# A decoder layer on one core: low halves of expert weights placed singly and in a wait, unread TensorE products, a result table by token, and half of the final sums on TensorE

## The chip, the cores and the metric

The kernel runs on one core of one Trainium2 chip. The metric is the device time of one execution in microseconds. The engines are named as in the profile: PE (TensorE matmul), PEld (its weight loads), DVE (VectorE), ACT (ScalarE), POOL (GpSimd), SP (SyncE, which only issues DMAs here).

## The reference, cut to what matters

A pre-norm decoder layer on 16 sequences of 64 tokens (T = 1024), width D = 256. Self-attention has 32 query heads and 8 key/value heads of 64 with rotary positions and a causal mask. Cross-attention attends over the width (8 heads). The feed-forward part is a shared expert (width 352) and 16 experts (width 176), of which each token takes four. All in float32:

```python
x = x + self_attention(layernorm(x), Wq, Wk, Wv, Wo)
x = x + cross_attention(layernorm(x), ctx, W_q, W_k, W_v, W_o)
xf = layernorm(x).reshape(T, D)
scores = sigmoid(xf @ gate_w.T)
masked = where(group is one of the best 2 of 4, scores + expert_bias, -inf)
idx = top_k(masked, 4)
w = scores[idx] / sum(scores[idx])
y[t] = sum over the 4 experts e of w[t, e] * ((silu(xf[t] @ w1[e]) * (xf[t] @ w3[e])) @ w2[e])
z = (silu(xf @ sw1) * (xf @ sw3)) @ sw2
x = x + y + z
```

## The kernel before

Tokens stand in NT = 8 tiles of 128. Wide products keep float32 accuracy by splitting both operands into a high half, rounded to fp32r, and a low half, the rest: `split3` (L128 to L130) issues hi x hi, lo x hi and hi x lo into one PSUM bank. So each weight and each activation needs a rounded copy (ACT) and a subtraction (DVE), and names with "low" are these subtractions.

`qkv_phase` normalises x, transposes it (L504, 16 transposes in two halves), makes the high and low halves of the result (ACT L432, DVE L464) and projects queries, keys and values; DVE multiplies by cosines and sines (L476), POOL adds the rotated halves (L413, L414). Before that POOL clears three staging tensors (L397, semaphore `s_zero`).

`attention_phase` holds all the rest. Its self-attention and cross-attention are interleaved by a table of steps. Behind the last step every engine has a hand-written tail. PE's tail finishes the cross-attention, transposes the normed rows (`normed_T`) and computes the gate logits (`tile_logits`, `logits_back`). DVE meanwhile makes low halves of weights: `shared_low` for the shared expert (L1311), `weight_low(e)` for expert e (L1320, 1216 columns, or 304 when it is cut in four pieces). Then ACT takes the exponentials (L1099) and DVE computes the denominator (L1397) and the choice of four experts. Counting the rows of each expert gives `inverse`: which of the 4096 (rank, token) pairs each of the 47 blocks of 128 rows holds. From `inverse` come `src_i` (rows to gather, L1466, L1467) and `dst_i` (rows of the result table `rows` in HBM, L1468, L1469). During that, the shared expert's tiles (`z_tile`, first additions L1386) fill the engines.

The block loop runs over NB = 47 blocks. POOL gathers rows (`rows_in`, L941) and scatters results (`rows_out`, L947), alternately in a fixed pattern; PE transposes the rows (L1835), multiplies with up and gate weights, transposes the gated product (L1857) and multiplies with the down weights; ACT does silu (L1128), high halves and the copy to the result buffer (L1139, three buffers in turn); DVE does `gated` (L1493), `h_low` (L1499), `x_low` (L1506), and in the blocks 0 to 11 behind `x_low` one `weight_low` of four pieces.

At the end SP loads the result table, rank by rank (four loads of 1 MB, L880; rank r waits until blocks up to 44 + r are scattered, since the ranks of a token go by expert number), DVE adds each tile and rank with its weight (L1533, 32 operations) and SP stores the output in four parts (L884).

## Time and profile before

| | us |
|---|---|
| median of 3 runs | 461.3 (460.99 to 461.45) |
| the profiled execution | 458.1 |
| its span in the trace | 456.3 |
| PE busy | 388.1 (85% of the span) |
| DVE busy | 346.5 (76%) |
| ACT busy | 195.6 (43%) |
| POOL busy | 212.4 (47%) |

The span runs from the first to the last instruction of the trace; the execution's own time has 1.8 us more around it. The busy shares are averages over stages with different limits: the projections take the first 79 us, self-attention runs to about 240, the cross-attention's tail to 272, routing and the first shared tiles to 303, the last shared tiles to 318, the block loop to 434, and the loads, sums and stores the rest. In the rows below a timeline line gives start, length, engine and source line, what is written and read, and in brackets the idle time before it with its releaser.

### The profile page before, as it was taken

To read this page: it belongs to the slowest core of one execution; us is meant where nothing else is said; L and a number is where in the kernel's file an instruction comes from. 1 tells how busy PE (TensorE), PEld (TensorE's weight loads), DVE (VectorE), ACT (ScalarE), POOL (GpSimd) and SP (SyncE) were. 2 spreads that over 40 slices of the span, in tenths; PEclk is the share of its full clock that TensorE was granted. 3 is DMA by queue.
4 is the path that set the end of the run, shared out by engine and by line. 5 is a ranking of instruction groups with operands and counts; after the bars stand their busy time and mean duration, and the time that the engine had idled before them with its cause. 6 is when DMAs were issued, how large, how long until landed. Compare 5 with 4: busy or idle time off the path is not lost.

```text
span 456.3 us, 8428 instructions
## 1 busy us (share of the span) xinstructions
PE 388.1 (85%) x2515; PEld 340.3 (75%) x2515; DVE 346.5 (76%) x772; ACT 195.6 (43%) x468; POOL 212.4 (47%) x204
## 2 busy tenths in 40 slices
PE   1999999879999999999996585796999999997900
PEld 0788887769989898989884355695888899986800
DVE  5799995987788898888967899967998654343337
ACT  2212233344546464654744352343974555444400
POOL 4199997233323231322402200027887777777520
PEclk9999999999999999999999988989999999999975
DMA  4342212756445252510108160008822333222276
GB/s 149 138 140 69 69 52 46 168 146 138 93 95 117 48 115 59 115 35 0 42 1 316 46 244 22 1 23 290 309 94 94 92 104 91 80 51 78 57 235 225
DMA packets 39715, 48.92 MB, mean 107 GB/s; under 512 B 22172, under 2 KB 30751, under 8 KB 39424
## 3 DMA queue, kind: packets, MB, share of 16 engines
q1 hardware_dynamic: 35168, 38.10, 28.8%
q0 software_dynamic: 4512, 10.37, 7.7%
q8 instruction: 19, 0.31, 0.3%
q14 instruction: 16, 0.13, 0.1%
HBM read 29.57 MB, written 8.26 MB: 83 GB/s over the span
## 4 chain that ended last, share of the span: by engine, by line
PE 46%; DVE 22%; issue 5%; DMA 4%; POOL 3%; ACT 1%; DVEq 0%; SPq 0%; POOLq 0%; ACTq 0%
PE ps_outT L1577 5%; PE ps_scores L1555 5%; PE ps_scores L128 3%; PE ps_scores L129 2%; PE ps_scores L130 2%; PE ps_y L128 2%; PE ps_y L129 2%; PE ps_x_scores L128 2%; PE ps_y L130 2%; DMA ranked_rows<-expert_rows 2%; PE ps_probsT L1565 2%; DVE probabilities L1197 2%; DVE row_max L1193 1%; PE ps_x_scores L129 1%; PE ps_x_scores L130 1%
## 5 line engine op out<-in xcount | busy, mean ns | idle before, releaser
L892 POOL TENSOR_TENSOR probabilities<-probabilities,row_inv 128x512 f32<-128x512 f32 x32 | 34.1, 1065 | 102.7 <-DVE row_inv L1205 102.7
L947 POOL DMA_INDIRECT expert_rows<-rows_out,row_target x47 | 50.1, 1066 | 17.9 <-issue 13.5
L969 ACT ACTIVATE probabilities<-probabilities 128x512 f32<-128x512 f32 x32 | 20.2, 631 | 62.2 <-DVE probabilities L1197 62.2
L128 PE MATMUL ps_y<-wo_hi,out_T_hi 128*128 128x256 f32 x128 | 40.2, 314 | 0.0
L129 PE MATMUL ps_y<-wo_lo,out_T_hi 128*128 128x256 f32 x128 | 36.0, 282 | 0.0
L130 PE MATMUL ps_y<-wo_hi,out_T_lo 128*128 128x256 f32 x128 | 36.0, 281 | 0.0
L1577 PE MATMUL ps_outT<-probs_T,v_blocks 128*128 128x256 f32 x128 | 33.8, 386 | 1.8 <-DVE out_T_lo L1174 1.8
L1555 PEld LDWEIGHTS ps_scores<-k_blocks,q_tile 128*128 128x128 f32 x256 | 33.9, 193 | 1.5
L1555 PE MATMUL ps_scores<-k_blocks,q_tile 128*128 128x128 f32 x256 | 33.7, 275 | 0.0
L1174 DVE TENSOR_TENSOR out_T_lo<-ps_outT,out_T_hi 128x512 fp32r<-128x512 f32 x32 | 22.0, 688 | 14.7 <-ACT out_T_hi L982 14.6
L1193 DVE TENSOR_REDUCE row_max<-ps_scores 128x8 f32<-128x512 f32 x32 | 21.9, 685 | 7.6 <-PE ps_scores L1555 7.3
L128 PEld LDWEIGHTS ps_y<-wo_hi,out_T_hi 128*128 128x128 f32 x128 | 24.3, 190 | 2.7 <-issue 2.3
L941 POOL DMA_INDIRECT first_rows<-token_rows,row_source x6 | 6.4, 1063 | 41.1 <-DVE row_source L1467 39.6
L1577 PEld LDWEIGHTS ps_outT<-probs_T,v_blocks 128*128 128x128 f32 x128 | 21.8, 190 | 5.0 <-issue 2.9
L1320 DVE TENSOR_TENSOR experts<-expert_raw,experts 128x304 fp32r<-128x304 f32 (+1 forms) x52 | 25.1, 538 | 0.0
L476 DVE TENSOR_TENSOR q_tile<-ps_transposed,cos_sin 128x1024 f32<-128x1024 f32 x20 | 23.6, 1215 | 1.8 <-PE ps_transposed L130 1.8
L129 PEld LDWEIGHTS ps_y<-wo_lo,out_T_hi 128*128 128x128 f32 x128 | 24.3, 190 | 0.4
L130 PEld LDWEIGHTS ps_y<-wo_hi,out_T_lo 128*128 128x128 f32 x128 | 24.3, 190 | 0.0
L1197 DVE TENSOR_TENSOR probabilities<-ps_scores,row_max 128x512 f32<-128x512 f32 x32 | 22.1, 691 | 1.1
L1565 PE MATMUL ps_probsT<-ident,probabilities 128*128 128x128 f32 x128 | 19.5, 275 | 2.8 <-POOL probabilities L892 2.6
L1202 DVE TENSOR_REDUCE row_sum<-probabilities 128x8 f32<-128x512 f32 x32 | 21.6, 675 | 0.0
L1506 DVE TENSOR_TENSOR rows_T_lo<-ps_y,rows_T_hi 128x256 fp32r<-128x256 f32 x24 | 10.1, 421 | 14.5 <-ACT rows_T_hi L1123 13.3
(335 smaller groups left out, 1295.5 us busy)
## 6 DMA issues: line engine op xcount, KB each, us to landing
expert_raw<-in_experts SPq DMA_DIRECT2D x16, 608.0 KB, 7.1
q_tile<-q_rotated SPq DMA_DIRECT2D x64, 128.0 KB, 2.4
ranked_rows<-expert_rows SPq DMA_DIRECT2D x4, 1024.0 KB, 6.9
w_raw<-in_wqk SPq DMA_DIRECT2D x10, 256.0 KB, 2.7
wo_raw<-in_wo SPq DMA_DIRECT2D x2, 1024.0 KB, 5.1
k_blocks<-k_rotated SPq DMA_DIRECT2D x64, 32.0 KB, 1.9
v_blocks<-v SPq DMA_DIRECT2D x32, 64.0 KB, 2.2
x<-in_x SPq DMA_DIRECT2D x4, 256.0 KB, 3.5
```

What stands on the lines that cost most here:

```text
L128: pe.matmul(out, w[0][w_sl], x[0][x_sl], start=first, stop=False)
L129: pe.matmul(out, w[0][w_sl], x[1][x_sl], start=False, stop=False)
L130: return pe.matmul(out, w[1][w_sl], x[0][x_sl], start=False, stop=last)
L476: last = nc.vector.tensor_tensor(pr[a].rearrange("p m (b s) -> p m b s", s=SEQ), bc(ps[:, a, :].rearrange("p (b s) -> p b s", s=SEQ), 1, 2 ...
L892: nc.gpsimd.tensor_tensor(e, e, bc(ri[:, q % 4, :], 2, SEQ), ALU.mult).then_inc(s_norm, 1)
L947: nc.gpsimd.indirect_dma_start(out=rows, out_offset=bass.IndirectOffsetOnAxis(ap=dst_i[:, b:b + 1], axis=0), in_=yb[:, b % 3, :], in_offse ...
L1193: nc.vector.tensor_reduce(mx[:, r % 2, :], part, AX.X, ALU.max).then_inc(s_max, 1)
L1197: nc.vector.tensor_tensor(EX[:, r % 4, :, :].rearrange("p x (g s) -> p (x g) s", g=2), part, bc(mx[:, r % 2, :], 2, SEQ), ALU.subtract).th ...
L1320: last = nc.vector.tensor_tensor(com.W[:, lo], com.raw[e][:, j * n:(j + 1) * n], as_f32(com.W[:, hi]), ALU.subtract)
L1555: last = nc.tensor.matmul(ps_s[r % 2][:, x * P:(x + 1) * P], Q[ring][:, gh, m0:m0 + P], KB[ring][:, gh, s, b, :], start=False, stop=x == 3)
L1565: last = nc.tensor.transpose(ps_p[:, x * P:(x + 1) * P], EX[:, q % 4, x, :], ident[:])
L1577: last = nc.tensor.matmul(ps_o[:, x * 2 * P:(x + 1) * 2 * P], VB[ring][:, b, 2 * x + gh, :], PT[:, q % 2, x, :], start=True, stop=True)
```

## The change

- **Start.** PE issues five fp32 products of a cleared tensor (128x512) when the first clearing is done, and one more behind each half of the 16 transposes. Nobody reads them.
- **Cross-attention's tail.** PE issues 23 bf16 products of 128x512 that nobody reads: 3, 3, 4 and 2 among the last cross-attention steps and 4, 4 and 3 among the logits.
- **Weights' low halves.** `weight_low(0)` leaves its place between the two `shared_low`; `weight_low(0)` and `(1)` stand in front of DVE's wait for `inverse`, `(2)`, `(3)` and `(4)` one place later each than `(1)`, `(2)` and `(3)` stood. Experts 5 to 15 become 44 single pieces of 304 columns, one behind `gated`, one behind `h_low`, one behind `x_low`, and a fourth in blocks from 12 on.
- **Result table.** The result of token t and rank r goes to row 4t + r and no longer to 1024r + t; three more DVE operations on 128x48 compute it.
- **Loads.** Rank 0 of all tiles is loaded (1 MB) when 44 blocks are scattered. Ranks 1 to 3 come in four loads of two tiles each (768 KB, 3 KB per row) when all 47 are; the fourth also waits for the first to land.
- **Sums.** Tiles 0, 1, 4 and 6 are summed on DVE (16 operations), tiles 2, 3, 5 and 7 on PE: a product of the identity with x, and one fp32 product of 128x256 per rank with a diagonal matrix of the weights. DVE makes the diagonals in blocks 42 to 45 (four operations of 128x512), ACT copies the four sums. The stores follow as the pairs of tiles are done.

```diff
+            def busy(n):
+                for _ in range(n):
+                    nc.tensor.matmul(ps_v[0][:], k_mem[0][:, 0:P], k_mem[0][:, 0:HALF], start=True, stop=True)
+
+            pe.wait_ge(s_zero, 1)
+            busy(5)
             pe.wait_ge(s_const, 32)
...
                     last.then_inc(s_tr, 1)
+                busy(1)
...
-        YL = com.ranked[:].rearrange("p (k t d) -> p k t d", k=TOPK, t=NT)
+        YL = com.ranked[:].rearrange("p (t k d) -> p t k d", k=TOPK, t=NT)
+        by_token = rows.rearrange("(t p k) d -> p t k d", p=P, k=TOPK)
+        adds, sums_of = (0, 1, 4, 6), (2, 3, 5, 7)
...
+            for j in range(3):
+                sp.wait_ge(b_out[j], 16 * len(range(j, NB - TOPK + 1, 3)))
+            sp.dma_start(YL[:, :, 0, :], by_token[:, :, 0, :]).then_inc(s_yl[0], 16)
+            for j in range(3):
+                sp.wait_ge(b_out[j], 16 * len(range(j, NB, 3)))
+
+            def other_ranks(c):
+                sp.dma_start(YL[:, 2 * c:2 * c + 2, 1:TOPK, :], by_token[:, 2 * c:2 * c + 2, 1:TOPK, :]
+                             ).then_inc(s_yl[1 + c % 3], 16)
...
+            other_ranks(0)
+            other_ranks(1)
+            other_ranks(2)
+            sp.wait_ge(s_yl[1], 16)
+            other_ranks(3)
...
+            for j in range(NT // 2):
+                act.wait_ge(s_ranks, j + 1)
+                nc.scalar.copy(X[:, sums_of[j], :], sums[j]).then_inc(s_copied, 1)
...
             shared_low(0)
-            weight_low(0)
             shared_low(1)
...
             z_tile(3)
+            weight_low(0)
+            weight_low(1)
 
             dve.wait_ge(s_inverse, 1)
...
             then(nc.vector.tensor_scalar(empty[:], inverse, 0.0, float(2 * TOPK * T), ALU.is_equal, ALU.mult))
-            nc.vector.scalar_tensor_tensor(dst_i[:], inverse, 1.0, empty[:], ALU.subtract, ALU.add).then_inc(s_dst, 1)
+            then(nc.vector.tensor_copy(token_f[:, 0, :], src_i[:, 1, :]))
+            then(nc.vector.scalar_tensor_tensor(empty[:], token_f[:, 0, :], TOPK - 1.0 / T, empty[:], ALU.mult, ALU.add))
+            then(nc.vector.tensor_scalar(token_f[:, 1, :], inverse, 1.0, 1.0 / T, ALU.subtract, ALU.mult))
+            nc.vector.tensor_tensor(dst_i[:], token_f[:, 1, :], empty[:], ALU.add).then_inc(s_dst, 1)
             z_tile(4)
...
             for i in range(NB + 1):
                 if i < NB:
                     gated(i)
+                weight_piece()
                 if i >= 1:
                     h_low(i - 1)
+                weight_piece()
                 if i + 2 < NB:
                     x_low(i + 2)
-                if DVE_FIRST + i < E:
-                    weight_low(DVE_FIRST + i, 4)
+                weight_piece()
+                if i >= 12:
+                    weight_piece()
...
+                if 0 <= i - DIAG < NT // 2:
+                    j = i - DIAG
+                    dve.wait_ge(f_down, NT + DIAG - 2)
+                    nc.vector.tensor_tensor(diagonal[:, j, :, :], bc(ident[:], 1, TOPK),
+                                            bc(wk[:, sums_of[j], :], 2, P), ALU.mult)
...
+            def busy(bank, n):
+                for _ in range(n):
+                    nc.tensor.matmul(bank[:], ident_b[:], mask[:].rearrange("p x n -> p (x n)"), start=True, stop=True)
...
             tile_logits(0)
+            busy(ps_xo, 4)
             normed_T(1)
             normed_T(2)
+            busy(ps_xo, 4)
             tile_logits(1)
             logits_back(0)
+            busy(ps_xo, 3)
             tile_logits(2)
...
+            for j in range(NT // 2):
+                nc.tensor.matmul(sums[j], ident[:], X[:, sums_of[j], :], start=True, stop=False)
...
+            pe.wait_ge(s_yl[0], 16)
+            for j in range(NT // 2):
+                weighted(j, 0)
+            pe.wait_ge(s_yl[2], 16)
+            other_ranks(0)
+            other_ranks(1)
+            pe.wait_ge(s_yl[3], 16)
+            other_ranks(2)
+            pe.wait_ge(s_yl[1], 32)
+            other_ranks(3)
```

In the rows of order that follow, the line numbers of the kernel before are those of the profile; the changed kernel's own are some 40 higher. DVE around the gate's denominator (`g_den`), before: the shared expert's low halves with expert 0's between them.

```order
L1311 TENSOR_TENSOR experts<-shared_up_raw,experts 128x1408
L1320 TENSOR_TENSOR experts<-expert_raw_51,experts 128x1216
L1311 TENSOR_TENSOR experts<-shared_down_raw,experts 128x768
L1367 CAST earlier_tokens<-consts 128x128
L1397 TENSOR_SCALAR g_den<-g_exp 128x128
```

DVE at the row numbers (`row_source`, `row_target`) in the changed kernel: experts 0 and 1 stand ahead of them.

```order
L1420 TENSOR_TENSOR gated_T_lo<-ps_x_queries,gated_T_hi 128x384
L1359 TENSOR_TENSOR experts<-expert_raw_51,experts 128x1216
L1359 TENSOR_TENSOR experts<-expert_raw_52,experts 128x1216
L1507 TENSOR_SCALAR row_source<-ps_y 128x48
L1508 TENSOR_SCALAR row_source<-row_source 128x48
L1510 TENSOR_SCALAR row_empty<-ps_y 128x48
L1511 CAST row_token<-row_source 128x48
L1512 SCALAR_TENSOR_TENSOR row_empty<-row_token,row_empty 128x48
L1513 TENSOR_SCALAR row_token<-ps_y 128x48
L1514 TENSOR_TENSOR row_target<-row_token,row_empty 128x48
```

Expert 0's 1216 columns have left the row ahead of the denominator and, with expert 1's, stand where DVE waits for `ps_y`.

DVE in the first blocks of the loop, before (one round of a block is `gated`, `h_low`, `x_low`, pieces):

```order
L1493 TENSOR_TENSOR gated<-ps_x_scores,silu 128x176
L1499 TENSOR_TENSOR gated_T_lo<-ps_probsT,gated_T_hi 128x256
L1506 TENSOR_TENSOR rows_T_lo<-ps_outT,rows_T_hi 128x256
L1320 TENSOR_TENSOR experts<-expert_raw_56,experts 128x304 x4
L1493 TENSOR_TENSOR gated<-ps_scores,silu 128x176
```

The same place in the changed kernel:

```order
L1538 TENSOR_TENSOR gated<-ps_x_scores,silu 128x176
L1359 TENSOR_TENSOR experts<-expert_raw_56,experts 128x304
L1544 TENSOR_TENSOR gated_T_lo<-ps_probsT,gated_T_hi 128x256
L1359 TENSOR_TENSOR experts<-expert_raw_57,experts 128x304
L1551 TENSOR_TENSOR rows_T_lo<-ps_outT,rows_T_hi 128x256
L1359 TENSOR_TENSOR experts<-expert_raw_57,experts 128x304
L1538 TENSOR_TENSOR gated<-ps_scores,silu 128x176
```

A burst of four has become single pieces, three to a round.

PE behind the last block's down product, in the changed kernel (before, nothing follows there):

```order
L1975 MATMUL ps_scores<-x,ident 128x256
L1975 MATMUL ps_x_scores<-x,ident 128x256
L1975 MATMUL ps_outT<-x,ident 128x256
L1975 MATMUL ps_y<-x,ident 128x256
L1979 MATMUL ps_scores<-ranked_rows,weight_diagonals 128x256
L1979 MATMUL ps_x_scores<-ranked_rows,weight_diagonals 128x256
L1979 MATMUL ps_outT<-ranked_rows,weight_diagonals 128x256
L1979 MATMUL ps_y<-ranked_rows,weight_diagonals 128x256
L1979 MATMUL ps_scores<-ranked_rows,weight_diagonals 128x256 x3
L1979 MATMUL ps_x_scores<-ranked_rows,weight_diagonals 128x256 x3
L1979 MATMUL ps_outT<-ranked_rows,weight_diagonals 128x256 x3
L1979 MATMUL ps_y<-ranked_rows,weight_diagonals 128x256 x3
```

Twenty products, of which the last twelve read ranks 1 to 3.

## Rows read from the trace of the kernel before

**Rows 1.** Stretches: PE, PEld, DVE, ACT, POOL busy us (instructions), PE clock, DMA share, GB/s

```profile
19.00:79.00 60.00, 59.34 (x262) 48.81 (x260) 52.52 (x50) 13.96 (x25) 54.54 (x40) 1.00 0.29 87
...
318.00:350.00 32.00, 30.35 (x199) 26.66 (x200) 30.48 (x87) 23.06 (x58) 25.91 (x21) 1.00 0.50 182
350.00:426.00 76.00, 71.72 (x500) 66.06 (x500) 35.98 (x100) 37.62 (x124) 58.27 (x59) 1.00 0.32 86
...
439.00:456.30 17.30, 0.00 (x0) 0.00 (x0) 12.14 (x31) 0.00 (x0) 0.00 (x0) 0.50 0.76 242
```

**Rows 2.** Timeline of PE, transposes and first projection

```profile
10.03 2.21 PE L504 MATMUL ps_transposed<-ident,q_tile 128*128 128x128 f32 x8 [10.03 <-DVE q_tile L228]
...
15.45 0.63 PE L129 MATMUL ps_transposed<-xnT_lo,wv_hi 128*128 128x512 f32 x1
15.88 0.63 PE L130 MATMUL ps_transposed<-xnT_hi,wv_lo 128*128 128x512 f32 x1
...
19.23 0.40 PE L129 MATMUL ps_transposed<-xnT_lo,wv_hi 128*128 128x512 f32 x1
19.46 0.39 PE L130 MATMUL ps_transposed<-xnT_hi,wv_lo 128*128 128x512 f32 x1
```

**Rows 3.** Chain of waits, two fp32 products of 128x256 (four passes)

```profile
102.57 0.86 PE ps_outT L1577 x4
```

**Rows 4.** Timelines of DVE and POOL at the start

```profile
13.46 1.96 DVE L464 TENSOR_TENSOR xnT_lo<-ps_transposed,xnT_hi 128x512 fp32r<-128x512 f32 x3
...
21.20 1.30 POOL L413 TENSOR_TENSOR k_rotated<-q_tile 128x512 f32<-128x512 f32 x1 [11.27 <-DVE q_tile L476]
```

**Rows 5.** Timelines of PE, ACT and DVE at the gate logits

```profile
268.60 0.28 PE L128 MATMUL ps_outT<-experts 128*16 128x256 f32 x1 [0.28 <-DVE experts L1305]
...
270.12 0.42 PE L1721 MATMUL ps_y<-ident,g_logits_T 16*128 16x16 f32 x4 [0.67 <-ACT g_logits_T L1065]
...
270.58 0.28 ACT L1099 ACTIVATE g_exp<-ps_y 128x128 f32<-128x128 f32 x1 [0.51 <-PE ps_y L1721]
...
272.24 0.22 DVE L1397 TENSOR_SCALAR g_den<-g_exp 128x128 f32<-128x128 f32 x1
```

**Rows 6.** Timelines of DVE and POOL at the row numbers

```profile
302.46 0.21 DVE L1466 TENSOR_SCALAR row_source<-ps_y 128x48 int32<-128x48 f32 x1 [2.86 <-PE ps_y L1809]
...
303.78 1.20 POOL L941 DMA_INDIRECT first_rows<-token_rows,row_source  x1 [39.62 <-DVE row_source L1467]
```

**Rows 7.** Timeline of POOL in the block loop, and L947's landings (us)

```profile
323.38 2.05 POOL L941 DMA_INDIRECT wx<-token_rows,row_source  x1 [0.30 <-issue]
...
330.70 2.13 POOL L941 DMA_INDIRECT rows_in<-token_rows,row_source  x1 [0.30 <-issue]
...
338.59 1.24 POOL L947 DMA_INDIRECT expert_rows<-rows_out,row_target  x1 [0.30 <-issue]
...
DMA to landing us min/median/max: 2.1/2.5/6.4
```

**Rows 8.** Timeline of DVE in the loop, and the groups of L1320 by form

```profile
322.99 1.62 DVE L1320 TENSOR_TENSOR experts<-expert_raw,experts 128x304 fp32r<-128x304 f32 x4
...
325.45 1.62 DVE L1320 TENSOR_TENSOR experts<-expert_raw,experts 128x304 fp32r<-128x304 f32 x4
...
L1320 DVE TENSOR_TENSOR experts<-expert_raw,experts 128x304 fp32r<-128x304 f32 x48 | 19.4, 465 | 0.0
L1320 DVE TENSOR_TENSOR experts<-expert_raw,experts 128x1216 fp32r<-128x1216 f32 x4 | 5.7, 1413 | 0.0
```

**Rows 9.** The loads of L880 (issue, landing) and DVE's sums behind them

```profile
438.44 0.38 SPq L880 DMA_DIRECT2D ranked_rows<-expert_rows  x1
...
L880 SPq DMA_DIRECT2D ranked_rows<-expert_rows x4: 377/450/1432, 432.9 to 439.5; - x4
...
DMA to landing us min/median/max: 5.3/6.9/10.6
...
443.86 9.82 DVE L1533 SCALAR_TENSOR_TENSOR x<-ranked_rows,g_weight,x 128x256 f32<-128x256 f32 x24 [2.39 <-DMA ranked_rows<-expert_rows]
```

More of the change, by code:

```diff
@@ L546, in attention_phase @@
     DVE_FIRST = EARLY
+    DIAG = 42
     steps = Steps(NUN, 2, 2)
@@ L666, in attention_phase @@
         ps_z, ps_m = ps_x
+        sums = [x[:, 0:D] for x in ps_a + ps_x]
         logits = ps_m[:, 0:NT * E]
@@ L761, in attention_phase @@
         s_out = k.sem("e_out")
+        s_ranks = k.sem("e_ranks_summed")
+        s_copied = k.sem("e_sums_copied")
         block = ctx.enter_context(nc.Block())
@@ L1312, in shared_low, with weight_low @@
                                         ).then_inc(f_slo, 1)
-            def weight_low(e, parts=1):
+            def weight_low(e, parts=1, some=None):
                 dve.wait_ge(com.s_whi, e + 1)
                 n = W_E // parts
-                for j in range(parts):
+                for j in some or range(parts):
                     hi = slice(slot(e) + j * n, slot(e) + (j + 1) * n)
@@ L1321, in weight_low @@
                                                    as_f32(com.W[:, hi]), ALU.subtract)
-                last.then_inc(com.s_wlo, 1)
+                if j == parts - 1:
+                    last.then_inc(com.s_wlo, 1)
             for c in range(4):
@@ L1484, in _ @@
             z_tile(5)
-            weight_low(1)
+            weight_low(2)
             z_tile(6)
-            weight_low(2)
+            weight_low(3)
             z_tile(7)
@@ L1510, in _, with weight_piece @@
             z_added(NT - 1)
-            weight_low(3)
+            weight_low(DVE_FIRST)
             x_low(1)
+            pieces = iter((e, j) for e in range(DVE_FIRST + 1, E) for j in range(4))
+            def weight_piece():
+                for e, j in itertools.islice(pieces, 1):
+                    weight_low(e, 4, range(j, j + 1))
             for i in range(NB + 1):
@@ L1527, in _, with add @@
                     then(nc.vector.tensor_tensor(wk[:], wk[:], bc(wsum[:, 1, :], 2, TOPK), ALU.mult))
-            for r in range(TOPK):
-                for t in range(NT):
-                    dve.wait_ge(s_yl[r], 16)
-                    if r:
-                        dve.wait_ge(s_fin, (r - 1) * NT + t + 1)
-                    nc.vector.scalar_tensor_tensor(X[:, t, :], YL[:, r, t, :], wk[:, t, r:r + 1], X[:, t, :],
-                                                   ALU.mult, ALU.add).then_inc(s_fin, 1)
+                if 0 <= i - DIAG < NT // 2:
[3 more added lines that the diff above has]
+                                            bc(wk[:, sums_of[j], :], 2, P), ALU.mult)
+            added = {}
+            def add(t, r):
+                if r:
+                    dve.wait_ge(s_fin, added[t])
+                added[t] = 1 + max(added.values(), default=0)
+                nc.vector.scalar_tensor_tensor(X[:, t, :], YL[:, t, r, :], wk[:, t, r:r + 1], X[:, t, :],
+                                               ALU.mult, ALU.add).then_inc(s_fin, 1)
+            dve.wait_ge(s_yl[0], 16)
+            for t in adds:
+                add(t, 0)
+            dve.wait_ge(s_yl[1], 16)
+            for r in range(1, TOPK):
+                add(0, r)
+                add(1, r)
+            dve.wait_ge(s_yl[3], 16)
+            for r in range(1, TOPK):
+                add(4, r)
+            dve.wait_ge(s_yl[1], 32)
+            for r in range(1, TOPK):
+                add(6, r)
         @block.tensor
@@ L1739, in _ @@
             keys_values(*seven)
+            busy(ps_s[1], 3)
             cross_projected(*five)
+            busy(ps_s[1], 3)
             pe.wait_ge(x_res, NT - 2)
@@ L1743, in _ @@
             cross_scores(*seven)
+            busy(ps_s[1], 4)
             cross_probs_T(*six)
             cross_mixed(*six)
+            busy(ps_s[1], 2)
             cross_probs_T(*seven)
@@ L1887, in _, with weighted, other_ranks @@
                     rows_T(i + 2)
+            for j in range(NT // 2):
+                nc.tensor.matmul(sums[j], ident[:], X[:, sums_of[j], :], start=True, stop=False)
+            pe.wait_ge(f_h, NT + NB)
+            def weighted(j, r):
+                return nc.tensor.matmul(sums[j], diagonal[:, j, r, :], YL[:, sums_of[j], r, :],
+                                        start=False, stop=r == TOPK - 1)
+            def other_ranks(j):
+                for r in range(1, TOPK):
+                    last = weighted(j, r)
+                last.then_inc(s_ranks, 1)
+            pe.wait_ge(s_yl[0], 16)
[8 more added lines that the diff above has]
+            other_ranks(3)
 def decoder_layer(nc, d, out):
```

26 lines of the change are left out of this document (17 added, 9 removed).

## The prediction

> **What bounds the kernel now.** I read the table of stretches first [rows 1]. In the projections (19 to 79) PE has no slack, 59.34 busy of 60 us. From 318 to 426 PE is nearly full again (30.35 of 32, 71.72 of 76), VectorE is full only to 350 (30.48 of 32, then 35.98 of 76). After 439 PE is idle, VectorE sums, DMA moves 242 GB/s, and the clock granted to PE is 0.50. In between, the work passes from engine to engine, and a stage hangs on the one before through its data: what is won early moves all that follows. The profiled execution took 458.1 us, 3.2 below the median of the runs (461.3): the sum is made against 458.1 and 3.2 is added at the end. A difference of under 0.2% (0.9 us) can't be told from none by a measurement of this kernel.
>
> **Start of TensorE.** PE is idle to 10.03, then transposes (2.21 us for eight), then runs its first projection at a pitch of 0.43 us per pass over 512 columns (15.45 to 15.88), and at 0.23 (19.23 to 19.46) only from 19 on [rows 2]: until there it had the lower clock. The change gives it five fp32 128x512 products of zeros before the transposes and one behind each half of them. Two fp32 passes over 256 columns take 0.43 (0.86 for four) [rows 3], so such a product takes 0.86 us, or 1.72 at the lower clock, and five take 4.3 to 8.6: they fit ahead of 10.03. The first projection starts at about 14.9 either way, because VectorE's low halves (three from 13.46 on) give its operands, not the last transposes [rows 4]. If the clock is up by then, the ten passes up to 19.23 take 10 x 0.23 rather than 4.3: **-2.0 us**. It goes through: PE has no slack behind it [rows 1], and POOL's first rotation (21.20, after 11.27 of waiting) hangs on these passes [rows 4]. At worst the clock isn't up: the second transposes then start at 12.24 + 1.72 = 13.96, the projection at 13.96 + 2.2 + 1.72 = 17.9, and as the clock rises near 19 all the same, eight passes of 0.23 come later: +1.8. The Trainium skill (TensorE: Matmul & The Clock Gate, Part 4: PE-mode transpose) says that transposes don't count as work for the clock as products do. That speaks against this part: by it the clock could be lost again among the transposes, and this term would be +1.8. The trace does not contradict it, since 16 transposes left the clock at its lower level.
>
> **Tail of the cross-attention.** The gate's denominator starts at 272.24, right behind VectorE's low halves of weights; what it reads was ready at 270.86 (270.58 + 0.28) [rows 5]. Expert 0's 1.41 us [rows 8] are taken from in front of it, which alone would give back 1.4. But unread bf16 products stand in PE's row too, 4 + 4 + 3 of 512 columns among the logits, 0.23 each [rows 2]. The first four lie in a wait for VectorE. Of the other seven (1.6 us), the waits of 0.28 and 0.67 take some 0.8 [rows 5]. The exponentials then end near 271.6 and the denominator starts at 271.7: **-0.55**. Bounds: -1.4 (fillers free) and +0.7 (all seven on the path, 270.86 + 1.6, and half a microsecond of handing over). The twelve fillers earlier in that row stand in waits for other engines; I give them nothing.
>
> **Routing.** Low halves 0 and 1 now stand ahead of the row numbers, where VectorE waits 2.86 us for PE, from 299.60 to 302.46 [rows 6]. Two of 1.41 fill 2.8 of it. It fits by 0.04 us; what didn't fit would delay POOL, whose gathers start behind these numbers (303.78) [rows 6]. The three added operations on 128x48 stand behind the source rows, so the first gather doesn't see them; POOL has its run of gathers to do before it reads targets: **0.0**, with +0.3 as the dear end.
>
> **Block loop.** From 303.78 on POOL issues gathers and scatters with 0.30 between them and no other wait [rows 6, 7]: 59 of them fill the 76 us from 350 to 426. One takes 58.27/59 = 0.99 there, from 318 to 350 25.91/21 = 1.23 [rows 1]: 5.1 us more than at the later rate. Four in a row from 323.38 to 330.70 take over 2 us; afterwards every second one is 1.24 long, as at 338.59 [rows 7]. VectorE in that time does a burst of four low halves of 1.62 us in each round of 2.46 (322.99 to 325.45) [rows 8]. The change puts 44 pieces of 0.40 (19.4/48) [rows 8] singly between the other products, three or four per block, over 14 blocks. VectorE's round falls to 2.46 - 0.40 = 2.06, under POOL's (nine operations of 1.29 for five blocks: 2.33), so POOL sets the pace. The long holds go; from 334 on bursts cost 0.12 per operation on the mean, and I take 0.11 over the 25 operations of 14 blocks, 2.7 us in place of 5.1: **-2.4**. Bounds: 0 (the hold goes by VectorE's share of time, however it is cut) and -5.1. The last gather and the last blocks move by as much. The Trainium skill (SBUF — State Buffer, SBUF: two separate sides) says that a VectorE operation with two operands in SBUF and a GpSimd operation lock one port pair for a whole instruction each. By it a hold is at most one piece, 0.4 us; the rows of over 2 us in the bursts agree. The four diagonals (blocks 42 to 45) go into VectorE's free half: +0.1 for the last rounds.
>
> Result rows now go to token x 4 + rank. They are 47 scatters of the same size, but neighbours in a block lie further apart. Landing is 2.5 us in the median, 6.4 at most [rows 7]. Three result buffers take turns, so landing + 0.41 for ACT's copy + 0.30 for POOL must stay under 3 x 2.33 = 7.0.
>
> **End.** Now three 1 MB loads go out from 438.44 to 439.5; the first lands at 443.86, the last 10.6 us after its issue, at 450.1 [rows 9]. The 24 additions behind the first take 9.82 us, 0.41 each, and end at 453.68 [rows 9]: the sums end 3.6 us behind the loads. With the change all four loads of 768 KB wait for the last scatter, which only the one at 439.5 does now; I start them 0.9 later than the first of the three. 2 MB land from 443.86 to 450.1, so 1.5 MB (tiles 0 to 3) are there at 443.86 + 1.56 + 0.9 = 446.3, and all at 451.0. VectorE then has three additions to do, to 452.2. PE has 24 passes from 446.3 on, 0.215 each at full clock [rows 3], 0.43 at half. The granted clock is 0.50 for the whole stretch behind 439 [rows 1]. Rank 0 lands at 432.9 + 5.3 = 438.2 [rows 9] and its products keep PE busy to some 440 only, so I begin at half clock; at the start products ran at half pitch for 4.0 us before it rose [rows 2]. That is 9.3 passes in 4.0 and 14.7 in 3.2 us: 446.3 + 7.2 + 0.41 for ACT's copy = 453.9: **+0.2**. Bounds: -1.0 (full clock: 451.0 + six passes 1.3 + 0.41 = 452.7) and +3.3 (all at half: 446.3 + 10.3 + 0.41 = 457.0).
>
> **Sum.** -2.0 - 0.55 + 0.0 - 2.4 + 0.1 + 0.2 = -4.65: 453.4 by the profile, **456.6** as a median.
>
> **The rivals.**
> - *The loop gives nothing.* For it: VectorE stays at 2.06 of each 2.33 us beside POOL. Against: the long operations lie in the bursts [rows 7, 8]. + 2.4: 459.0. Chance 0.17.
> - *PE's sums run at half clock to the end.* For it: 0.50 is what this stretch has [rows 1]. Against: 24 passes without a gap. +3.3 in place of +0.2: 459.7. Chance 0.12.
> - *The clock isn't up at the first projection.* For it: 16 transposes didn't raise it [rows 2]; against: five long products ahead of them. +1.8 in place of -2.0: 460.4. Chance 0.06.
> - *More comes back.* POOL is hardly held: -5.1 in place of -2.4 in the loop, 453.9; or loads with rows of 3 KB land sooner than with rows of 1 KB, which gives up to 1.2 at the end beside it. Chance 0.13.
> - *Slower: scatters into the table by token land late.* With landing L, each block is longer by (L + 0.71 - 7.0)/3 once L passes 6.3 us. Over 47 blocks the gain of 4.65 is eaten at L = 6.6; at 7.0 the blocks are 11 us longer: 467. For it: one landing of 6.4 exists. Against: the median is 2.5 [rows 7]. Chance 0.04.
> - The forecast, 455.4 to 457.8, has the rest, 0.48.
>
> **Range and chances.** 453.7 to 459.5 leaves out the slow case, most of those at 459.7 and 460.4, and the outer part of the one at 453.9: some 2 in 10. Under 460.4, faster by over 0.2%, lie all but the slow case and the dear part of the two next to it: 0.91; within 0.2%: 0.05; slower: 0.04.
>
> **What would show it.** Start: a pitch of 0.23 right from the first projection; POOL's first rotation at 19.2. Cross tail: the denominator 2.5 earlier than now. Routing: VectorE's wait for the row numbers shrinks from 2.86 to a rest near 0, POOL's first gather is 2.5 earlier. Loop: no POOL operation of 2 us in the first 14 blocks, the last gather some 5 earlier than now. End: the time from the last product to the end is as before, PE's sums begin at half pitch. It is wrong if POOL keeps the long operations, if the end is over a microsecond longer, or if ACT waits for scatters in each block.

## The result, and the profile after

The changed kernel takes **455.5 us** in the median (455.16 to 456.71, 4 runs) beside 461.1 (459.96 to 461.45) of the kernel before: a ratio of 0.9891, 95% interval 0.9866 to 0.9915, which is 5.0 us less. The kernel before was timed again beside every set of runs below, with medians from 460.3 to 461.1, so kernels are compared by their ratios to it. Forecast were 456.6 and a range from 453.7 to 459.5. The profiled executions differ by less: 455.4 against 458.1 us. The one of the kernel before lies 3 us under its median; a second one, profiled later, took 460.0. So below each stage is compared over all traces that have it.

The start. PE's timeline of the changed kernel:

```profile
1.77 7.16 PE L500 MATMUL ps_v<-k_blocks 128*128 128x512 f32 x10 [1.77 <-POOL k_blocks L397]
9.79 1.65 PE L510 MATMUL ps_transposed<-ident,q_tile 128*128 128x128 f32 x8 [0.86 <-DVE q_tile L228]
11.27 1.02 PE L500 MATMUL ps_v<-k_blocks 128*128 128x512 f32 x2
...
15.06 0.39 PE L129 MATMUL ps_transposed<-xnT_lo,wv_hi 128*128 128x512 f32 x1
15.29 0.40 PE L130 MATMUL ps_transposed<-xnT_hi,wv_lo 128*128 128x512 f32 x1
```

The first projection now has a pitch of 0.23 from its second pass on, against 0.43 in [rows 2]. POOL's first rotation follows at 19.09 (21.20 in [rows 4]).

The tail of the cross-attention, PE and then DVE:

```profile
262.47 1.32 PE L1801 MATMUL ps_x_out<-mask,ident_b 128*128 128x512 bf16 x4
263.63 0.60 PE L1774 MATMUL ps_probsT<-ident,q_rotated 128*128 128x128 f32 x4
...
269.90 0.23 DVE L1436 TENSOR_SCALAR g_den<-g_exp 128x128 f32<-128x128 f32 x1 [0.38 <-ACT g_exp L1134]
...
300.12 0.21 DVE L1507 TENSOR_SCALAR row_source<-ps_y 128x48 int32<-128x48 f32 x1 [0.56 <-PE ps_y L1895]
```

The denominator now waits for the exponentials (0.38), which it didn't in [rows 5]. It is 2.34 earlier than before, of which the start gave 2.1. The wait for the row numbers has shrunk from 2.86 [rows 6] to 0.56.

POOL in the block loop, the same operations as in [rows 7]:

```profile
321.45 1.13 POOL L976 DMA_INDIRECT wx<-token_rows,row_source  x1 [0.30 <-issue]
323.06 1.02 POOL L982 DMA_INDIRECT expert_rows<-rows_out,row_target  x1 [0.48 <-issue]
325.57 1.28 POOL L982 DMA_INDIRECT expert_rows<-rows_out,row_target  x1 [1.49 <-ACT rows_out L1174]
327.16 1.00 POOL L976 DMA_INDIRECT rows_in<-token_rows,row_source  x1 [0.30 <-ACT rows_out L1174]
...
418.61 1.51 POOL L976 DMA_INDIRECT f_xn<-token_rows,row_source  x1 [0.30 <-issue]
...
431.60 0.99 POOL L982 DMA_INDIRECT expert_rows<-rows_out,row_target  x1 [0.30 <-issue]
```

The operations of over 2 us are gone. The second scatter waits 1.49 us for ACT's result, a wait that [rows 7] don't have; the second trace of the kernel before has one of 1.47. The last gather takes 1.51 and not 0.99 us, while DVE makes a diagonal (the row below lies in the same stretch):

```profile
418.56 0.68 DVE L1585 TENSOR_TENSOR weight_diagonals<-ident,g_weight 128x512 f32<-128x512 f32 x1
```

The end, PE and ACT:

```profile
442.93 2.93 PE L1979 MATMUL ps_scores<-ranked_rows,weight_diagonals 128*128 128x256 f32 x6 [6.66 <-DMA ranked_rows<-expert_rows]
445.65 2.31 PE L1979 MATMUL ps_x_scores<-ranked_rows,weight_diagonals 128*128 128x256 f32 x6
447.80 1.46 PE L1979 MATMUL ps_outT<-ranked_rows,weight_diagonals 128*128 128x256 f32 x6
449.09 1.46 PE L1979 MATMUL ps_y<-ranked_rows,weight_diagonals 128*128 128x256 f32 x6
...
450.59 0.37 ACT L1193 COPY x<-ps_y 128x256 f32<-128x256 f32 x1 [0.92 <-PE ps_y L1979]
```

Six passes take 2.93 us, then 2.31, then 1.46 twice: PE begins at its lower clock after 6.66 us without work and gets the full one some 4 us later. DVE is done at 448.3; PE and its copies end the kernel.

**The stages over all traces.** Four stages, each the difference of two starts in the timelines (the last one: to the end of the span). A: first transpose to POOL's first rotation. B: DVE's last `xrow_inv` before 240 us to POOL's first gather; beside it PE's mean granted clock from 240 to 303. C: first gather to last scatter. D: last scatter to the end. From the rotation to that `xrow_inv` it is 218.2 to 218.3 us in every kernel. The last columns are the median in us and the ratio to the kernel before with its interval. Each of A to D is one trace's: traces with the same loop lie up to 0.8 us apart in C (with bursts 1.8), those with the same end up to 1.4 apart in D.

| kernel | A | B (clock) | C | D | median | ratio |
|---|---|---|---|---|---|---|
| before | 11.2 | 64.3 (0.92) | 131.7 | 20.8 | 461.1 | 1 |
| before, second trace | 10.4 | 66.0 (0.84) | 133.0 | 21.3 | 460.0 | |
| start products only | 9.3 | 64.3 (0.92) | 133.5 | 20.9 | 459.9 | 0.9985 (0.9968 to 1.0002) |
| changed | 9.3 | 64.1 (0.92) | 130.2 | 22.0 | 455.5 | 0.9891 (0.9866 to 0.9915) |
| no start products | 11.1 | 63.8 (0.95) | 129.6 | 22.0 | 455.8 | 0.9911 (0.9888 to 0.9934) |
| none between transposes | 10.1 | 65.8 (0.89) | 129.4 | 22.4 | 456.7 | 0.9908 (0.9885 to 0.9930) |
| bursts of four | 9.3 | 64.3 (0.92) | 133.5 | 21.7 | 458.7 | 0.9973 (0.9950 to 0.9996) |
| four, not in one row | 9.3 | 63.9 (0.95) | 131.3 | 21.2 | 456.8 | 0.9929 (0.9901 to 0.9957) |
| three in a row | 9.3 | 65.5 (0.89) | 129.4 | 22.6 | 455.6 | 0.9885 (0.9849 to 0.9920) |
| no unread bf16 products | 9.3 | 67.1 (0.78) | 129.8 | 21.9 | 455.8 | 0.9893 (0.9858 to 0.9928) |
| old end | 9.3 | 65.6 (0.89) | 129.4 | 20.9 | 455.4 | 0.9892 (0.9867 to 0.9918) |
| new loads, all sums on DVE | 9.3 | 66.6 (0.86) | 129.5 | 20.0 | 452.7 | 0.9837 (0.9815 to 0.9858) |
| PE busy ahead of the sums | 9.3 | 65.5 (0.89) | 129.6 | 19.3 | 452.8 | 0.9827 (0.9804 to 0.9850) |
| the same, 12 of 23 fillers | 9.3 | 64.0 (0.89) | 129.9 | 20.0 | 453.0 | 0.9870 (0.9834 to 0.9905) |

### The profile page after: what moved, and what is told of

Same layout as the page of the kernel before. It is cut to its first block, busy times and chain, and to the rows that moved or that the text cites. A ratio compares the mean times of both kernels' runs of the same rounds, so it can differ in the third digit from the quotient of the medians.

```text
span 453.6 us, 8556 instructions
## 1 busy us (share of the span) xinstructions
PE 409.0 (90%) x2592; PEld 352.4 (78%) x2592; DVE 343.4 (76%) x760; ACT 196.7 (43%) x472; POOL 209.8 (46%) x204
## 4 chain that ended last, share of the span: by engine, by line
PE 46%; DVE 20%; issue 6%; DMA 4%; POOL 4%; ACT 2%; POOLq 0%; SPq 0%; ACTq 0%; DVEq 0%
PE ps_outT L1651 5%; PE ps_scores L1629 5%; PE ps_scores L128 3%; PE ps_y L128 2%; PE ps_y L129 2%; PE ps_y L130 2%; PE ps_scores L130 2%; PE ps_scores L129 2%; PE ps_x_scores L128 2%; PE ps_probsT L1639 2%; DMA ranked_rows<-expert_rows 2%; POOL expert_rows L982 2%; DVE probabilities L1236 2%; DVE row_max L1232 1%; DMA expert_rows<-rows_out,row_target 1%
## 5 line engine op out<-in xcount | busy, mean ns | idle before, releaser
L982 POOL DMA_INDIRECT expert_rows<-rows_out,row_target x47 | 48.4, 1029 | 19.1 <-issue 12.7
L1359 DVE TENSOR_TENSOR experts<-expert_raw,experts 128x304 fp32r<-128x304 f32 (+1 forms) x49 | 27.3, 563 | 0.0
L1551 DVE TENSOR_TENSOR rows_T_lo<-ps_outT,rows_T_hi 128x256 fp32r<-128x256 f32 x23 | 9.7, 422 | 17.1 <-ACT rows_T_hi L1158 17.1
```

Source lines behind the costliest of these rows:

```text
L982: nc.gpsimd.indirect_dma_start(out=rows, out_offset=bass.IndirectOffsetOnAxis(ap=dst_i[:, b:b + 1], axis=0), in_=yb[:, b % 3, :], in_offse ...
L1359: last = nc.vector.tensor_tensor(com.W[:, lo], com.raw[e][:, j * n:(j + 1) * n], as_f32(com.W[:, hi]), ALU.subtract)
```

## The experiments

**The start**, undone in the changed kernel:

```diff
-            pe.wait_ge(s_zero, 1)
-            busy(5)
...
-                busy(1)
```

> The changed kernel without the products of zeros at the start (neither the five nor the one behind each half). Theory (the clock gives 2.1 us and all of it goes through to the end): POOL's first rotation is back from 19.09 at 21.2, and the median rises from 455.5 to 457.6. Rival (the stage behind would have absorbed it): the rotation is at 21.2, but the time stays within 0.7 us of 455.5.

Measured: A grows from 9.3 to 11.1, as expected, but the median only from 455.5 to 455.8; the two ratios differ by 0.2%, 0.9 us, within their intervals. The rotation itself came at 20.11, since the first transpose started at 9.06, 0.7 us sooner than in the changed kernel. So the traces show 1.1 to 1.9 us for this part (the kernels without it have A at 10.4, 11.1 and 11.2). The expected median of 457.6 did not come: what came is the rival's, within 0.7 us, though with the longer A. The ratio's interval, 0.9888 to 0.9934, is 2.1 us wide, as much as the effect asked for, so the medians neither confirm nor exclude it.

The same products added to the kernel before, and nothing else:

> The kernel before with only the products at the start added. Theory (1.1 to 1.9 us between the first transpose and POOL's first rotation, all of it kept): rotation 9.3 us behind the first transpose instead of 10.4 to 11.2, the stage from there to the last cross-attention row as before (218.3 us), and the median 1.1 to 1.9 lower: 458.7 to 459.5 beside 460.5. Rival (the kernel loses it in the stretch from 240 to 303, where the clock falls): rotation as said, median 460.5.

A is 9.3 again and B as in the first trace of the kernel before, so up to the loop nothing of it is lost. But C is 133.5, 1.8 longer than in that trace and 0.5 longer than in the second, about what A gave. The median falls by 0.4 us, less than the 1.1 to 1.9 expected; the ratio's interval, 0.9968 to 1.0002, is a gain of up to 1.5 us or none. The profiled execution (457.5) was the shortest of twelve (to 461.1): one trace is not the median. What the longer ones lose was not recorded.

Only the products behind each half of the transposes taken away:

```diff
-                busy(1)
```

> The changed kernel with the five products ahead of the transposes but without the one behind each half. By the page on PE-mode transposes (they don't count as work for the clock), the clock falls again among or behind the 16 transposes: rows at half pitch in the first projection, POOL's first rotation up to 1.9 us later against the first transpose, median up to 457.4. [...]

Here is PE's timeline, and under it two stretches with the columns of [rows 1]; the granted clock is the third number from the end:

```profile
1.77 6.71 PE L500 MATMUL ps_v<-k_blocks 128*128 128x512 f32 x10 [1.77 <-POOL k_blocks L397]
9.54 1.64 PE L510 MATMUL ps_transposed<-ident,q_tile 128*128 128x128 f32 x8 [1.06 <-DVE q_tile L228]
12.14 2.29 PE L510 MATMUL ps_transposed<-ident,q_tile 128*128 128x128 f32 x8 [0.96 <-DVE q_tile L228]
...
15.38 0.63 PE L130 MATMUL ps_transposed<-xnT_hi,wv_lo 128*128 128x512 f32 x1
```

```profile
13.00:16.00 3.00, 3.00 (x10) 2.27 (x10) 2.84 (x6) 1.17 (x2) 0.00 (x0) 0.50 0.01 5
16.00:17.00 1.00, 1.00 (x6) 0.77 (x5) 0.38 (x1) 0.00 (x0) 0.00 (x0) 0.82 0.00 0
```

I had thought that the clock would last through the transposes by itself, with A at 9.3 and a median of 455.5. It did not: the clock was up for the first eight transposes (1.64 us), is 0.50 from 13 on, the second eight take 2.29 and the projection begins at half pitch. The last product had ended at 8.5; the transposes between did not keep the clock. The Trainium skill (TensorE: Matmul & The Clock Gate, Part 4: PE-mode transpose) says that transposes don't count as work for the clock as products do, and this trace agrees with it. The products between the halves save 0.8 us of A (10.1 against 9.3), the five ahead of the transposes 1.0 (11.1 without any). The median, 456.7, lies 1.2 above the changed kernel's, with a ratio that is not clear of it.

**Low halves.** Bursts of four put back:

```diff
-                weight_piece()
...
+                if DVE_FIRST + 1 + i < E:
+                    weight_low(DVE_FIRST + 1 + i, 4)
```

> The changed kernel with the low halves of experts 5 to 15 in bursts of four behind x_low (blocks 0 to 10), all else as changed. Theory (bursts hold POOL): three or four POOL operations of over 2 us come back between the operations 14 and 17 of its run, the last gather is 2 to 2.5 us later, median 457.5 to 458. Rival 1 (VectorE's share of the time holds POOL, however it is cut): POOL's operations and the median as in the changed kernel, 455.5. Rival 2 (POOL is held, but another engine's pace in the first blocks takes it up): long operations, median within 0.7 of 455.5.

POOL's timeline with the bursts, and the two of DVE's bursts in which the first two of these operations start:

```profile
328.74 2.02 POOL L982 DMA_INDIRECT expert_rows<-rows_out,row_target  x1 [0.30 <-issue]
331.07 2.13 POOL L976 DMA_INDIRECT rows_in<-token_rows,row_source  x1 [0.30 <-issue]
333.50 2.16 POOL L982 DMA_INDIRECT expert_rows<-rows_out,row_target  x1 [0.30 <-issue]
335.97 2.13 POOL L976 DMA_INDIRECT rows_in<-token_rows,row_source  x1 [0.30 <-issue]
```

```profile
328.26 1.62 DVE L1359 TENSOR_TENSOR experts<-expert_raw,experts 128x304 fp32r<-128x304 f32 x4
330.71 1.62 DVE L1359 TENSOR_TENSOR experts<-expert_raw,experts 128x304 fp32r<-128x304 f32 x4
```

Four operations of over 2 us are back and C is 3.3 us longer; the ratio rises by 0.8%, 3.8 us. This is the largest part of the gain. POOL's busy time says the same over all traces: from first gather to last scatter its 94 operations take 100.1 to 101.6 us in the four traces with bursts, and 97.2 to 98.4 in the nine with three pieces per block. Not every burst holds an operation. In each of the four traces just four operations take over 2 us, beside eleven or twelve bursts. All sixteen start 0.29 to 0.48 us behind a burst's start and end 0.82 to 0.89 behind its end, as the first two pairs above do: they seem to wait for the burst to end. But nine more operations start at that distance and take only 0.95 to 1.28, so the place is not all of it.

The next two kernels ask what in the bursts does it. Three per block, but in a row:

```diff
                     gated(i)
-                weight_piece()
...
                     h_low(i - 1)
-                weight_piece()
...
                     x_low(i + 2)
                 weight_piece()
+                weight_piece()
+                weight_piece()
```

> The changed kernel with the same three (from block 12 on four) low-half pieces per block, but all in a row behind x_low. VectorE's work and its share of the time are the same. Theory (POOL is held as long as such pieces follow each other without a gap, so their row counts and not only the single piece): operations of 1.7 us and more come back in the first blocks, first gather to last scatter takes 131 to 132.5 us and not 129.4 to 130.2, median 456.5 to 457.5. Rival 1 (a hold is one instruction long at most, as the page on the shared port pair has it): no operation over 1.5 us, 130 us, median 455.5. Rival 2 (it goes by VectorE's share of the time): the same 130 us.

```profile
323.32 1.31 POOL L982 DMA_INDIRECT expert_rows<-rows_out,row_target  x1 [0.44 <-issue]
325.82 1.19 POOL L982 DMA_INDIRECT expert_rows<-rows_out,row_target  x1 [1.19 <-ACT rows_out L1174]
```

```profile
323.28 1.23 DVE L1359 TENSOR_TENSOR experts<-expert_raw,experts 128x304 fp32r<-128x304 f32 x3
325.67 1.24 DVE L1359 TENSOR_TENSOR experts<-expert_raw,experts 128x304 fp32r<-128x304 f32 x3
```

No operation beside the rows of three takes over 1.31 us, and C is 129.4, the same as with single pieces. That the pieces stand singly is not what helps; my theory fell. But these operations start elsewhere, too: none of them at 0.29 to 0.48 behind the start of a row of three (0.04 and 0.15 above). Whether the row's length or the place of the start spares them is not told apart. Four per block, but at most two in a row:

```diff
-                if i >= 12:
-                    weight_piece()
+                weight_piece()
```

> The changed kernel with four low-half pieces per block from the first block on (one behind gated, one behind h_low, two behind x_low), so 11 blocks and not 14 have them, as many per block as before the change but not four in a row. Rows of three did not hold POOL, so what is left is told apart here. Theory 1 (a row of four, 1.62 us, is what holds POOL for over a microsecond): no POOL operation of over 1.6 us in the blocks, first gather to last scatter 129.4 to 130.2 us, median 455.5. Theory 2 (a VectorE round without a gap, 2.46 us, holds it, however the four are placed): operations of 2 us come back, 132 to 133.5 us, median 458 to 459.

```profile
328.77 1.52 POOL L982 DMA_INDIRECT expert_rows<-rows_out,row_target  x1 [0.30 <-issue]
...
336.13 1.50 POOL L976 DMA_INDIRECT f_xn<-token_rows,row_source  x1 [0.30 <-issue]
```

No operation takes over 1.52 us, as the first theory had it, but C is 131.3 and the median 456.8, between the two theories. Half of the 1.1 us over the changed kernel's trace is POOL's busy time (98.6 us against 98.0), half are waits. Two things seem to add up. Four pieces per block, with which VectorE's rounds of 2.45 us have no gap, cost 1.1 to 1.9 us in the loop. The four in one row cost another 2.1 beside the kernel with bursts (133.5; by the medians 1.9), though the first trace of the kernel before has only 131.7. With four per block the pieces also end after 11 blocks and not 14, which these runs don't tell apart from the full rounds. Why a row of three doesn't hold POOL as a row of four does stays open.

**The fillers in the cross-attention's tail.** All 23 taken out:

```diff
             tile_logits(0)
-            busy(ps_xo, 4)
             normed_T(1)
             normed_T(2)
-            busy(ps_xo, 4)
...
```

> The changed kernel without the 23 unread bf16 products in the tail of the cross-attention. Theory (they only stand in the way): the second transposes start 0.8 earlier, the denominator moves from 269.90 to 269.5, where VectorE's own row sets it, median 455.1. Rival (they hold the clock up for the routing): the denominator is 0.4 earlier, but rows at half pitch appear in the stretch behind or get longer, and the first gather is not earlier or is later, median 455.5 to 456.5.

Stretches of this kernel, then of the changed one (columns as in [rows 1], the clock is 0.66 and 0.60 here, then 0.98 and 0.85):

```profile
250.00:260.00 10.00, 7.67 (x35) 6.43 (x33) 7.05 (x21) 3.94 (x6) 2.38 (x8) 0.66 0.15 52
260.00:270.00 10.00, 8.01 (x32) 3.91 (x30) 8.49 (x26) 3.70 (x7) 0.70 (x1) 0.60 0.51 175
```

```profile
250.00:260.00 10.00, 5.80 (x39) 4.32 (x39) 8.20 (x23) 4.12 (x6) 2.38 (x8) 0.98 0.16 54
260.00:270.00 10.00, 9.28 (x48) 4.77 (x49) 7.95 (x26) 4.58 (x10) 0.70 (x1) 0.85 0.63 223
```

In the trace the clock falls for far longer, and the first gather comes 2.8 us later. But the six executions go from 452.3 to 457.8 with a median of 455.8. The table shows why one trace says little here: B goes with the mean clock, 63.8 at 0.95, 64.1 to 64.3 at 0.92, 65.5 to 65.8 at 0.89 (but 64.0 in the kernel without the fillers among the logits), 66.0 at 0.84, 66.6 at 0.86, 67.1 at 0.78, and the clock differs between executions of one kernel (0.92 and 0.84 before). That the clock sets B is inferred from these pairs; no run changed the clock alone. On the median the 23 fillers are worth nothing that was measured; whether they spare falls of the clock in enough executions to pay for the time that they take stays open.

Only the 11 among the logits taken out, from the kernel with PE busy ahead of the sums (below):

> The kernel with the six extra products before the sums (452.8), without the 11 unread products among the logits; the 12 earlier ones stay. Theory (the 11 delay the logits by up to 0.8 us and VectorE's row takes over 0.4 before that): the denominator starts right behind VectorE's cast, 452.4. Rival (they keep the clock from falling): 453 to 454, with more rows at half pitch between 260 and 303.

```profile
268.77 0.22 DVE L1406 CAST earlier_tokens<-consts 128x128 bf16<-128x128 f32 x1
268.91 0.22 DVE L1436 TENSOR_SCALAR g_den<-g_exp 128x128 f32<-128x128 f32 x1
```

The denominator follows right behind the cast, 31.5 us after that `xrow_inv` and not 32.6 as in the changed kernel. No trace with the 11 fillers has less than 32.3, so they cost some 0.9 to 1.1 us there. B is 64.0 at a mean clock of 0.89, where the kernels with all fillers have 65.5 to 65.8, so the trace keeps the gain up to the first gather. The median, 453.0 against 452.8, doesn't show it, and the 452.4 expected did not come; the ratio's interval is 0.7% wide.

**The end**, all of it undone (table by rank, loads by rank, 32 sums on DVE, no diagonals):

```diff
-            for t in adds:
-                add(t, 0)
...
+            for r in range(TOPK):
+                for t in range(NT):
+                    dve.wait_ge(s_yl[r], 16)
```

> The changed kernel with the result table by rank, the four loads by rank, all 32 sums on VectorE and no diagonals, as before the change; start, tail of the cross-attention, low halves as changed. Theory (the new end costs 1.2 us behind the last scatter and a diagonal holds one gather by 0.5): 18.2 us from the last scatter's end to the last sum's end as in the kernel before, median 453.8 to 454.3. Rival (the end of the kernel before is slower in most executions than in the one profiled, which would be where 3 us of the medians' difference come from): median 457 to 458.5.

D falls from 22.0 to 20.9, and the last gather isn't held; but the median is 455.4 against 455.5, not the 453.8 to 454.3 expected. The span of each execution was recorded beside its time. In spans the old end is ahead, as its D says: 452.7 in the median against 453.7. What lies outside the span is 1.8 us in the changed kernel and 2.0 to 3.3 in these six executions. The kernel before has the same end and 1.8, so why these have more stays open. By the time of an execution, the new end as it stands gains nothing and loses nothing. The rival, that the slower executions of the kernel before lose their time at its end, is out: this kernel has that end.

The new table and loads, but every sum on DVE:

```diff
-            dve.wait_ge(s_yl[3], 16)
...
+            for c, (sem, n) in enumerate(((s_yl[1], 16), (s_yl[2], 16), (s_yl[3], 16), (s_yl[1], 32))):
+                dve.wait_ge(sem, n)
+                for r in range(1, TOPK):
+                    add(2 * c, r)
+                    add(2 * c + 1, r)
```

> The changed kernel with all 32 sums on VectorE, in the order in which the four pair loads land; no diagonals, no sums on PE, no copies on ACT. Theory (the half on PE gains nothing because it runs at half clock and in one row): the last addition ends at 18.7 to 19.0 us behind the last scatter's end (the sums on PE: 19.4), and without a diagonal in the way of the last gather the median is 454.5 to 455. Rival (VectorE's 24 additions from the first landing on are what the change rightly halves): the last addition ends over 20 us behind the last scatter, median 457.

```profile
435.68 3.26 DVE L1571 SCALAR_TENSOR_TENSOR x<-ranked_rows,g_weight,x 128x256 f32<-128x256 f32 x8 [5.34 <-DMA ranked_rows<-expert_rows]
440.74 9.59 DVE L1571 SCALAR_TENSOR_TENSOR x<-ranked_rows,g_weight,x 128x256 f32<-128x256 f32 x24 [1.80 <-DMA ranked_rows<-expert_rows]
```

The 24 additions end at 450.33, 17.4 us behind the last scatter's start (432.94), where the sums on PE ended at 19.4. D is 20.0: 0.9 to 1.3 under the four traces with the old end, 2.0 under the changed kernel's and 1.2 to 2.7 under all seven with its end. So the loads by pairs are worth some 0.9 us, and moving half of the sums to PE costs some 2.0. The median, 452.7, is 2.8 us under the changed kernel's and lower than the theory's 454.5; D explains 2.0 of that. The diagonals explain little: in each of the nine traces that have them one to three of POOL's last operations take 1.3 to 1.5 us, in this one and with the old end none does, yet C is 129.4 and 129.5 without them and 129.4 to 130.2 with them and three pieces per block.

PE kept busy between rank 0 and the rest, as nothing else on PE needs that time:

```diff
             for j in range(NT // 2):
                 weighted(j, 0)
+            for _ in range(6):
+                nc.tensor.matmul(ps_p[:, 0:D], ident[:], X[:, 2, :], start=True, stop=True)
```

> The changed kernel with six more unread fp32 products of 128x256 on PE behind the rank-0 products, so that PE is idle for 4 to 5 us and not for 6.7 before the sums of ranks 1 to 3. Theory (the sums lose 2.4 us to the clock that fell ahead of them): the 24 passes take 5.2 us and not 7.6, the last copy ends about 1.3 + 0.4 us behind the last landing, and the median is 2.4 lower: 453.1. Rival (the clock falls anyway, as the products come too early): passes as in the changed kernel, 455.5.

```profile
437.98 2.75 PE L1991 MATMUL ps_probsT<-x,ident 128*128 128x256 f32 x12
441.79 1.56 PE L1979 MATMUL ps_scores<-ranked_rows,weight_diagonals 128*128 128x256 f32 x6 [1.06 <-DMA ranked_rows<-expert_rows]
443.19 1.46 PE L1979 MATMUL ps_x_scores<-ranked_rows,weight_diagonals 128*128 128x256 f32 x6
444.49 1.46 PE L1979 MATMUL ps_outT<-ranked_rows,weight_diagonals 128*128 128x256 f32 x6
446.43 1.56 PE L1979 MATMUL ps_y<-ranked_rows,weight_diagonals 128*128 128x256 f32 x6 [0.48 <-DMA ranked_rows<-expert_rows]
```

Every six passes take 1.5 us, PE waits 1.06 before them, not the 4 to 5 expected, and 0.48 for the last landing. D falls by 2.7 to 19.3; the kernel with 12 fillers has the same end and 20.0, so this end is 0 to 0.7 ahead of all sums on DVE. The median is **452.8 us**, ratio 0.9827 to the kernel before, against 452.7 and 0.9837 with all sums on DVE: these runs don't tell the two apart. Both beat both kernels of the case by over 2 us.

**The kernel before, profiled again:**

> The kernel before once more, for a second trace: its runs lie at 458.8 to 462.7, while the one profiled took 458.1. Theory (PE's clock falls at other places or more often from one execution to the next, in the stretch from 240 to 303): the stages up to 240 take the same time within 0.3 us, and a slower execution has more rows at half pitch between 240 and 303 and a later first gather. Rival (POOL is held differently each time): the first gather is where it was, and the loop from first to last gather is longer or shorter than 119.1 us by over 1 us.

Both theories have a part. A is 0.7 shorter, B 1.7 longer with the clock at 0.84, C 1.3 longer: four operations of over 2 us as well, but waits for ACT of 0.8 to 1.5 us ahead of them that the first trace hadn't. The two other traces with bursts have such waits too (1.5 and 0.7 to 0.9), so in C the first trace, against which the forecast was made, is the exception: 131.7 beside 133.0, 133.5 and 133.5.

## Why the prediction was right, and where it was not

The sum was -4.65; measured are -5.0 by the ratio and -2.7 between the two profiled executions. Direction and range held. That the sum is so near has luck in it. Against the first trace the stages come to -1.9, -0.2, -1.5 and +1.2 (the rest of the 2.7 lies ahead of the first transpose); against the second to -1.1, -1.9, -2.8 and +0.7. Of that 1.9 us in B, 1.7 are the difference between two executions of one kernel, which had the clock at 0.92 and 0.84 there. A tail and a loop that gave more than their terms against the second trace made up for an end and a start that gave less. Term by term:

- **Start, -2.0.** The mechanism held: 1.9 less in A against the first trace, 1.1 against the second. The medians show 0.3 to 0.9. That transposes might keep the clock by themselves, which the sum left open, is refuted.
- **Cross-attention's tail, -0.55.** Measured -0.24 in B against the first trace, -1.9 against the second, whose clock was at 0.84. The step "the first four lie in a wait for VectorE" failed: they stand in front of the second transposes, took 1.16 us at the lower clock (262.47 to 263.63), and the wait there had been 0.29. The 11 fillers cost 0.9 to 1.1 and not 0.8.
- **Routing, 0.0.** Two low halves fit, with 0.56 to spare, and the first gather moved by the same 2.34 as the denominator.
- **Block loop, -2.4 + 0.1.** The traces with bursts have C at 131.7, 133.0, 133.5 and 133.5, those with three pieces per block at 129.4 to 130.2: 3.2 us on the mean, and 1.5 between the two traces compared first. In POOL's busy time the term was near: 100.7 us in the first trace, 98.0 in the changed kernel's, 2.7 less where it said 2.4. Of that only 1.5 reach C, since POOL then waits 1.49 us for ACT's result, a wait that I had not named. "No other wait" was misread as well: the kernel before has waits for ACT of 1.74, 1.61 and 1.12 us ahead of three of its last scatters. The reason that I gave failed: the long holds do not go because the pieces stand singly, as a row of three holds no longer than single pieces do. Beside a row of four an operation takes 1.0 to 1.2 us more. The sentence that those rows agree with the port rule of the Trainium skill (SBUF — State Buffer, SBUF: two separate sides) was wrong: a wait for one instruction would have been 0.4 us, and that an operation waits several times no row shows. The last gather beside a diagonal took 0.5 longer and not 0.1, but C doesn't show it.
- **End, +0.2.** Measured +1.2 in D, and +1.0 between the means of the seven traces with this end and the four with the old one. I had written that the forecast is wrong if the end is over a microsecond longer: by that sign this step was wrong. The clock behaved as forecast (half for 4 us, then full), but the 24 passes took 7.6 us and not 7.2, and the 1.5 MB were there 11.3 us behind the last scatter and not 10.8.
- **The rivals.** Scatters into the table by token land as before (2.6 us in the median, 5.3 at most, against 2.5 and 6.4 in [rows 7]). Of the others none came as it stood: the loop gave something, PE's sums left the half clock after some 4 us, and the clock was up at the first projection.

## What to carry to other kernels

When a queue of another engine runs beside VectorE, look at how full VectorE's rounds are, not only at how its work is cut: with three pieces per round no POOL operation among them took over 1.3 us, a fourth cost over 1 us in the loop and four in a row some 3. Work moved to TensorE after a pause of 6.7 us started at half its clock here. Either fill the pause with unread products or leave the work where it is: without them the sums on PE cost some 2.0 us, with them they were level with VectorE's. And where the clock falls at other places in each execution, profile the kernel before twice ahead of comparing stages, and look at the medians too.

## What was not expected of the hardware

- With the clock up, eight transposes took 1.64 us; 4.5 us after the last product it was down in spite of transposes from 9.54 on (0.50 from 13 to 16).
- Executions of one kernel differ by the places where the clock falls between 240 and 303: mean 0.92 in one trace of the kernel before, 0.84 in the other, and 64.3 against 66.0 us.
- Beside rows of four VectorE operations of 0.4 us, four of POOL's DMA issues per trace take 2.0 to 2.2 in place of 1.0 us. Each starts 0.29 to 0.48 us behind the row's start and ends 0.82 to 0.89 behind its end. Beside rows of three an issue takes at most 1.3.
